# Twelve of 54 ranking rounds, with packing and scatter, placed in the phases of a sort

### Which function is being tuned?

```
# layer 0: attention by cosine between the two ends of each edge
Hn = H / max(norm(H), 1e-12)
e = exp(sum(Hn[dst] * Hn[src]) - max over dst)
out = segment_sum(e / segment_sum(e) * H[src], dst)
# layer 1: messages relu([x_src, x_dst, edge_attr] W1) W2, summed by dst, then a GRU cell
# layer 2: relational sum, XW[etype, src] * edge_weight, summed by dst
# layer 3: two transformer convolutions with a softmax over the edges of each dst
```

### What does the change do?

Of the 54 rounds, twelve (0 to 11) are ranked at the start of sort phases 1, 5 and 8 to 17, a whole round of seven steps in a row. ScalarE packs them before it waits for the sorted cells, and GpSimd's scatter, whose code is unchanged, follows the packing. The cells carry the other 42 rounds in their first 294 groups; the last 84 groups run without rounds.

```diff
--- before.py
+++ after.py
@@ -74,6 +74,9 @@
 CELL_UNROLL = 2 * CELL_ROUND
 NC = NBLK // NSC * CELL_ROUND
 CODE = 8
+RANK_BESIDE = (1, 5, *range(8, 18))
+EARLY = len(RANK_BESIDE)
+CELL_ROUNDS = NBLK // NSC - EARLY
 HOT = 90
 FILL = 19
 assert TAIL <= NC * G <= KEYS - -(-(EP * EC - EDGES) // P) and NODES < SIDE * P and EC % HOT == 0
@@ -379,23 +382,29 @@
             for t in range((NG // SLOTS4 - 1) * SLOTS4, NG + 3):
                 peeled(t)
 
-        def cell_sweep(e, step, beside=None):
+        def cell_sweep(e, step, beside, rounds):
 
             U = CELL_UNROLL
 
-            def peeled(t):
+            def peeled(t, with_rounds):
                 step(lambda off: Group(t + off, (t + off) % U, (t + off) // U) if 0 <= t + off < NC else None)
-                if beside and 0 <= t < NC:
+                if with_rounds and 0 <= t < NC:
                     beside(t // CELL_ROUND, t % CELL_ROUND)
+
+            def loop(first, end, with_rounds):
+                with e.Fori(first, end) as q:
+                    for c in range(U):
+                        step(lambda off: Group(q * U + (c + off), c + off, q))
+                        if with_rounds:
+                            beside(q * 2 + c // CELL_ROUND, c % CELL_ROUND)
             for t in range(-2, U):
-                peeled(t)
-            with e.Fori(1, NC // U - 1) as q:
-                for c in range(U):
-                    step(lambda off: Group(q * U + (c + off), (c + off) % U, q))
-                    if beside:
-                        beside(q * 2 + c // CELL_ROUND, c % CELL_ROUND)
+                peeled(t, True)
+            loop(1, rounds // 2, True)
+            for t in range(rounds // 2 * U, (rounds // 2 + 1) * U):
+                peeled(t, True)
+            loop(rounds // 2 + 1, NC // U - 1, False)
             for t in range((NC // U - 1) * U, NC + 3):
-                peeled(t)
+                peeled(t, False)
 
         def wait_done(e, count, g, back=0):
 
@@ -763,7 +772,7 @@
                     v = cell_values(at(0))
                     cell_sums(at(0), v[0:G])
             pe.wait_ge(s_code, 1)
-            cell_sweep(pe, step)
+            cell_sweep(pe, step, lambda r, c: None, CELL_ROUNDS)
 
             pe.wait_ge(s_X, 2)
             pe.wait_ge(s_wts, 16 * len(WEIGHTS))
@@ -944,14 +953,15 @@
                     exponentials(at(0))
                 if at(2):
                     sources(at(2))
+            for r in range(EARLY):
+                for j in range(NSC):
+                    pack(r, j)
             act.wait_ge(s_code, 1)
 
             def beside(r, c):
-                if c in (1, 3, 5) and not (isinstance(r, int) and r == 0):
-                    pack(r - 1, c // 2)
-            cell_sweep(act, cell_step, beside)
-            for j in range(NSC):
-                pack(NBLK // NSC - 1, j)
+                if c in (1, 3, 5) and not (isinstance(r, int) and (r == 0 or r > CELL_ROUNDS)):
+                    pack(r + EARLY - 1, c // 2)
+            cell_sweep(act, cell_step, beside, CELL_ROUNDS)
 
             def copy_pairs(dst_, width, on_pe, copied, func=ACT.Copy, first=4, **kw):
 
@@ -1179,6 +1189,14 @@
             mask3, csum3 = (t.rearrange("p (v c) -> p v c", c=RC) for t in (mask_r, csum_r))
 
             next_slot, first = slot_at[:, 0, :], slot_at[:, 1, :]
+
+            def rank_beside(r, k):
+                if not (isinstance(r, int) and r >= CELL_ROUNDS):
+                    rank_step(r + EARLY, k)
+
+            def rank_early(r):
+                for k in range(CELL_ROUND):
+                    rank_step(r, k)
 
             def rank_step(r, k):
 
@@ -1401,9 +1419,13 @@
                     dve.wait_ge(s_part, turns[n[0]].before + parts)
 
                 at = 0
+                r = 0
                 for m in range(1, 19):
                     parts = 2 if m == 17 else KPARTS
                     end = parts * 4 * P
+                    if m in RANK_BESIDE:
+                        rank_early(r)
+                        r += 1
                     bits = list(range(m - 1, 13, -1))
                     if m == 18:
 
@@ -1515,7 +1537,7 @@
                         onehots(at(2))
                     if at(-1):
                         add_cells(at(-1))
-                cell_sweep(dve, step, rank_step)
+                cell_sweep(dve, step, rank_beside, CELL_ROUNDS)
                 dve.wait_ge(Cells.acc.sem, NC)
                 link(V.tensor_scalar(stat[:, 0, :], outv[:, :, NV - 1], 1e-30, None, ALU.max))
                 link(V.reciprocal(stat[:, 1, :], stat[:, 0, :]))
```

### Where does the old version spend its time?

One profiled execution on the slowest core, in us unless ns is written; L12 is line 12 of the kernel. 1 busy time (PEld: TensorE's weight loads), 2 busy tenths in 40 slices (PEclk: granted clock), 3 DMA queues, 4 the chain that ended last, 5 costly groups with the idle time before them and its releaser, 6 DMA issues.

```text
span 6779.4 us, 160488 instructions
## 1 busy us (share of the span) xinstructions
PE 4668.5 (69%) x39560; PEld 4045.1 (60%) x39561; DVE 4038.9 (60%) x12037; ACT 2638.9 (39%) x8748; POOL 4287.6 (63%) x4442
## 2 busy tenths in 40 slices
PE   2116989989966555556333333488888878888887
PEld 1116888878855555555333333377777767777776
DVE  7996555555555555553222222377777757777776
ACT  0005777777733333333000000144444434444443
POOL 0003656666667777772777777577777757777774
PEclk9756676575655555556555555555555555555555
DMA  3000000000012222223111111311111121111112
GB/s 124 0 0 13 21 21 21 22 21 21 21 36 41 40 41 40 40 40 50 26 26 26 26 26 26 25 26 26 26 26 26 26 23 26 26 26 26 26 26 22
DMA packets 245242, 195.85 MB, mean 29 GB/s; under 512 B 117815, under 2 KB 180463, under 8 KB 245162
## 3 DMA queue, kind: packets, MB, share of 16 engines
q0 software_dynamic: 141632, 134.12, 13.2%
q1 hardware_dynamic: 103530, 60.73, 3.3%
HBM read 152.12 MB, written 42.43 MB: 29 GB/s over the span
## 4 chain that ended last, share of the span: by engine, by line
PE 33%; POOL 26%; issue 22%; DVE 9%; DMA 9%; ACT 1%; POOLq 0%; ACTq 0%; DVEq 0%; SPq 0%
POOL xg L499 26%; PE PS L753 9%; DMA xg<-conv_nodes,gidx 6%; PE PS L652 4%; PE PS L735 3%; PE PS L745 2%; PE PS L643 2%; PE PS L737 2%; PE PS L736 2%; DVE qT_all L1292 2%; DVE qT_all L1293 2%; DMA xg<-relation_nodes,gidx 2%; PE PS L633 1%; PE PS L675 1%; PE PS L857 1%
## 5 line engine op out<-in xcount | busy, mean ns | idle before, releaser
L499 POOL DMA_INDIRECT xg<-conv_nodes,gidx x1808 | 1727.3, 955 | 653.0 <-issue 477.9
L482 POOL DMA_INDIRECT edges_by_destination<-row,slot_i x810 | 816.4, 1008 | 1097.4 <-ACT slot_i L920 882.7
L499 POOL DMA_INDIRECT xg<-relation_nodes,gidx x904 | 853.9, 945 | 389.5 <-issue 262.0
L499 POOL DMA_INDIRECT xg<-source_part,gidx x904 | 883.9, 978 | 293.6 <-issue 272.1
L857 PE MATMUL PS<-xg,sort_b 128*128 128x64 f32 x1808 | 441.2, 426 | 706.0 <-DMA xg<-relation_nodes,gidx 692.2
L652 PE MATMUL PS<-xg,sort_b 128*128 128x66 f32 x3616 | 879.8, 425 | 7.1 <-DVE sort_b L1674 3.5
L857 PEld LDWEIGHTS PS<-xg,sort_b 128*128 128x128 f32 x1808 | 402.4, 327 | 746.2 <-issue 680.9
L652 PEld LDWEIGHTS PS<-xg,sort_b 128*128 128x128 f32 x3616 | 809.8, 329 | 53.5 <-issue 43.6
L987 ACT ACTIVATE gidx<-sort_a 128x4 int32 (+1 forms) x678 | 140.5, 208 | 1572.7 <-PE PS L857 1100.6
L753 PE MATMUL PS<-qT_all,xg 128*128 x3024 | 639.4, 381 | 72.3 <-issue 68.6
L1592 DVE TENSOR_TENSOR OUT<-OUT,PS 128x65 f32 (+1 forms) x452 | 100.4, 222 | 956.7 <-PE PS L857 861.5
(11 more groups left out here) (316 smaller groups left out, 10625.4 us busy)
## 6 DMA issues: line engine op xcount, KB each, us to landing
xg<-conv_nodes,gidx POOLq DMA_INDIRECT x1808
edges_by_destination<-feat SPq DMA_DIRECT2D x1, 16872.0 KB, 52.1
rows<-edges_by_destination SPq DMA_DIRECT2D x226, 74.0 KB
xg<-source_part,gidx POOLq DMA_INDIRECT x904
xg<-relation_nodes,gidx POOLq DMA_INDIRECT x904
edges_by_destination<-row,slot_i POOLq DMA_INDIRECT x810
attr_in<-in_attr_dram SPq DMA_DIRECT2D x162, 79.4 KB
relation_nodes<-big SPq DMA_DIRECT2D x25, 256.0 KB, 4.1
```

The lines of the kernel that those rows point to most:

```text
L482: pool.indirect_dma_start(out=t_edge1[:, :], in_=row1[:, j, c * RF:(c + 1) * RF], in_offset=None, out_offset=bass.IndirectOffsetOnAxis(ap= ...
L499: pool.indirect_dma_start(out=xg[:, g.ring, j, cols], out_offset=None, in_=table[:, :], in_offset=bass.IndirectOffsetOnAxis(ap=gidx[:, g.r ...
```

### How fast was the old version?

| what | value |
| --- | --- |
| time, median of 3 runs | 6780.03 us (6776.93 to 6789.18) |
| time of the profiled execution | 6781.29 us |
| span of the profile | 6779.4 us |
| busy share: PE, DVE, ACT, POOL | 69%, 60%, 39%, 63% |
| first and last phase of the sort on the chain of waits | about 169 us, 535 us |
| first count matmul of the cells (L745) | 555.7 us |
| last sums of the cells (L753) on the chain | 1892.80 us |
| first 13 groups of the cells, L745 from first to last | 555.7 to 597.8 us |
| starts of the sums (L753) in six late groups | 1868.98 to 1889.45 us |
| L745 matmuls (four a group) in 571 to 646, 646 to 721 and 721 to 796 us | 84, 84, 84 |
| three small operations of a ranking round (L1204, L1202, L1201) | 204, 191, 153 ns |
| tables of the first sweep (L777) on the chain | 1923.01 us, for 20.43 us |

### What was predicted before the run?

The prediction took VectorE to bound the sort and TensorE the cells. Ranking 48.5 plus waits 4, minus 6 from turns and 10 from cells, gave about +37 us: 6817 us, range 6785 to 6836.

### Did it help?

The edit cost 0.77% of the run time.

The kernel became slower: 6834.0 us median after the change against 6784.6 us before, ratio 1.0077 (95% interval 1.0065 to 1.0089). By this ratio it is 52 us slower, with an interval of 44 to 60 us; the two medians themselves differ by 49.4 us. The profiled execution after has a span of 6832.8 us against 6779.4 us, 53.4 us more. The forecast was 37 us more. (The 6784.6 us are the three runs shown ahead of the prediction and a fourth. The experiments further on compare with 13 executions of the kernel before, median 6787.52 us.)

The account below looks back on a forecast made before the run.

Parts of the forecast that it names:

- the cells don't wait for the rounds: Cells: the chain runs through TensorE, 3.5 us a group; taking rounds from 84 of 378 groups gives back about 10 us.
- The rival: Cells: engine hand-overs hold groups; without rounds 2.9 us, 53 us or more saved, kernel near 6765 us; chance of faster 0.11.
- the end of packing and scatter is no gain: After the cells: an earlier end of packing and scatter gains nothing, since the first sweep waits for the tables.
- the ranking's own time: Sort: VectorE is the chain; a round of ranking costs it 4.0 us, twelve rounds 48.5 us.
- the waits between the steps: Sort: waits between dependent ranking steps add some 4 us for the twelve rounds.
- what comes back: Sort: ranking covers VectorE's waits behind TensorE turns, at most 6 us; cells: groups without rounds give about 10 us.

### Why the direction was right and the size too small

**Main cause.** A round of ranking is eight VectorE instructions over 15 columns of edges. The kernel is slower because VectorE is the chain of the sort, and the twelve rounds of ranking lengthen it by 55.1 us (374.9 to 430.0 us), while the cells, which lost them, end only 1.8 us sooner (1336.7 to 1334.9 us). With the packing and scatter put back beside the cells and only the ranking left in the sort, the sort was still 429.7 us and the kernel 6837.48 us, against 6834.0 us with the whole change. With the twelve rounds left out altogether the sort was 374.9 us again.

**Right: the cells don't wait for the rounds.** The prediction said that TensorE's stream sets their pace and that VectorE and ScalarE have room. After the change a group took 3.54 us with rounds beside it and 3.50 us without; the same last 84 groups took 3.53 us each before. Taking four of a group's 24 matmuls away, with all 54 rounds beside the cells, brought it to 3.03 us. The rival, groups held up by the ranking and packing and running at 2.9 us without them, falls with the same two numbers: without rounds ScalarE's idle time and VectorE's only grew. (Its forecast doesn't add up either: with 53 us saved in the cells and 46.5 us added in the sort it comes to about 6774 us, not 6765 us.)

**Right: the end of packing and scatter is no gain.** The last scatter was issued at 1680.0 us after the change and at 1919.6 us before, and the time from the last count matmul to the end stayed as it was (4886.8 and 4887.0 us).

**Right: the ranking's own time.** The prediction took twelve rounds of about 4.04 us from their durations beside the cells, 48.5 us. VectorE's busy time in the sort grew by 47.7 us; its instructions are as long there (0.97 us for the scan in both places), also with GpSimd's scatters running.

**Mis-sized: the waits between the steps.** The prediction allowed 4 us for them and named no row for it. VectorE's idle time in the sort rose by 7.4 us although 3.1 us of waiting for TensorE's turns (the passes of the keys through its transposes) went away, so the steps in a row brought 10.5 us. About 0.1 us stands ahead of a round's first instruction and of six of the seven that follow, 8.7 us for twelve rounds; the rest stands for the most part at the return to the sort's own exchanges. These waits were avoidable: with each step issued behind an exchange and ahead of the wait for it, the same twelve rounds cost 33.5 us in the sort instead of 55.1 us, and the kernel 29 us instead of 52 us. That is more than the 10.5 us, because each step then also overlapped with the exchange before it and filled the wait for that exchange.

Of this the Trainium skill, "VectorE: DVE Perf Modes", section "The DRAIN you can't avoid", says that the next operation starts only when the pipe is empty, that one which isn't held back starts earlier, and that in a chain of eight copies a semaphore after each cost nothing extra. The trace agrees with the earlier start: the two halves of an exchange, 0.95 us each with no wait between them, stand 0.87 us from start to start. It differs on the wait: with one it is 0.99 us, so here a wait costs 0.12 us, and the measurement decides.

**Mis-sized: what comes back.** The turns were to give back up to 6 us, the whole idle time of one window of 169 us, where the sort lasts 374.9 us and was idle for 14.7 us; they gave 3.1 us, since VectorE waited only 4.3 us for TensorE's turns in the first place. The cells were to give 10 us; they gave 1.8 us, the largest miss of the four terms. The 10 us came from a pace of 3.4 us in six late groups of the kernel before (seven starts of the sums, 1868.98 to 1889.45 us). Rounds still ran beside these groups, so their pace was no sign of what groups without rounds do, and six were too few: over that whole kernel, six groups in a row took between 3.36 and 3.69 us each, with a median of 3.51 us.

The sum was 48.5 + 4 - 6 - 10 = 37 us. Measured it is 47.7 + 10.5 - 3.1 - 1.8, with 0.1 us from the rest, 53.4 us between the profiled executions, and 52 us (44 to 60) by the ratio of the runs. The direction held and the median lies near the upper end of the stated range of 6785 to 6836 us; the difference of 37 us lies below the interval.

### What carries over to other kernels?

Work beside a stage costs next to nothing as long as another engine sets the stage's pace (here 84 groups won 2 us without it), even if the engines that carry it look more than half busy: ask which engine would let the stage run faster, before taking work away from the others. Moved to a stage where its own engine is the chain, the same work costs its full busy time plus a wait for each dependent step. If independent work must stand on a chain of dependent instructions, put it one piece at a time behind an instruction and ahead of the wait for it: here that took back 21.6 of 55.1 us.

### What did the runs show of the hardware that was not expected?

- Independent instructions of VectorE overlapped by 0.08 us (0.95 us long, 0.87 us apart), and a wait for the one before made it 0.99 us. So a step of 0.56 us took 0.48 us between exchanges and 0.67 us in a row of its own kind.
- The cells' pace hardly depends on the granted clock. In the kernel before, 84 count matmuls fell in 75 us at 0.59 (1650 to 1725 us) and again at 0.76 (1725 to 1800 us). From the sums of one group to those of the next the median is 3.51 us where both ran at the low level (191 pairs) and 3.49 us where both ran at the high one (58 pairs). In its timeline, a stretch at the low level (1.2 GHz):

```profile
1200.75 0.31 PE L735 MATMUL PS<-big 128*128 x1
...
1201.07 0.31 PE L735 MATMUL PS<-big 128*128 x1
...
1201.39 0.31 PE L735 MATMUL PS<-big 128*128 x1
...
1202.54 1.97 PE L753 MATMUL PS<-qT_all,xg 128*128 x8
```

and one at the high level (2.4 GHz):

```profile
1863.98 0.23 PE L735 MATMUL PS<-big 128*128 x1
...
1864.23 0.23 PE L735 MATMUL PS<-big 128*128 x1
...
1864.48 0.23 PE L735 MATMUL PS<-big 128*128 x1
...
1865.64 1.10 PE L753 MATMUL PS<-qT_all,xg 128*128 x8 [0.49 <-issue]
```

Three matmuls of 128 columns take 0.32 us at the low level, 0.107 us each, and 0.25 us at the high one, 0.083 us each. The Trainium skill, "TensorE: Matmul & The Clock Gate", section "Back-to-back issue gap", gives about 81 ns for each matmul of 128 columns in a sustained stream of weight loads and matmuls; at the high level the trace agrees. What the matmuls gain there TensorE loses in gaps, as the 0.49 us ahead of the sums, in which it waits for nothing that the profile shows. What fills these gaps wasn't tried.
- With the third matmul of each dot product left out, four matmuls fewer in a group saved 0.51 us, 0.127 us for each, more than the 0.107 us of the low clock, and again at both levels (medians 3.00 us a group at the low one, 2.99 us at the high one). Four weight loads and four register operations of TensorE's queue went with them. So the pace of the cells followed the number of instructions in that queue and not its clock; whether issuing them is what sets it was not tested.
